# An early padding and a single row number ahead of the first fetch, at the seam between routing and expert stage

### What is the reference?

```python
x = x + conv_block(_ln_c(x))            # depthwise 3x3, bn, relu, prune, pointwise 1x1, bn, relu, prune
t = _to_tokens(x)                       # [16, 784, 128]
# _L0_ffn_ref(_ln_t(t), wg, w0, w1, wo):
gate_logits = jnp.einsum('bsd,de->bse', x, wg)
top_vals, top_idx = jax.lax.top_k(gate_logits, 2)
top_w = jax.nn.softmax(top_vals.astype(jnp.float32), axis=-1)
dense_w = jnp.sum(jax.nn.one_hot(top_idx, 16) * top_w[..., None], axis=-2)
for e in range(16):
    h = jax.nn.silu(x @ w0[e]) * (x @ w1[e])
    out = out + dense_w[..., e:e + 1] * (h @ wo[e])
t = t + out
```

### Which lines change?

Four edits. ScalarE runs one Silu on a 128 x 1 scratch tile behind the image loop, in front of its paddings. SyncE issues its eight paddings in front of its wait for the table (`tbl_done`), where before they came behind the eight early fetches. SyncE reads the row numbers of the first round one at a time: each of the first eight right in front of its fetch, the last four behind them, instead of all twelve in front of the first. And TensorE issues 38 instead of 56 filler products behind the product that makes the table.

```diff
--- before.py
+++ after.py
@@ -88,6 +88,7 @@
         tap_diag = sb("tap_diag", [P, max(PE_TAPS), P])
         par = sb("par", [P, 10])
         eps = sb("eps", [P, 2])
+        silu_set = sb("silu_set", [P, 1])
         bn = sb("bn", [P, 16])
         ones_bf = sb("ones_bf", [P, P], BF16)
         before = sb("before", [P, P], BF16)
@@ -358,6 +359,8 @@
             sp.dma_start(sent[EXPERTS * REGION:, :].rearrange("(p t) c -> p t c", p=P),
                          padrow[:, 0:2 * SPARE, :]).then_inc(spare_done, 16)
 
+            sp.wait_ge(padat_done, 1)
+            pad(sp, mybir.EngineType.SP, 0)
             sp.wait_ge(tbl_done, 1)
 
             def load(s, g, u, loop, at):
@@ -395,11 +398,14 @@
 
             for k in range(2):
                 sp.wait_ge(sent_done[k], 16 * TOP * TPI * EARLY_IMAGES // 2)
-            at = load_table(mybir.EngineType.SP, 0, 0, False)
+            def row_number(u):
+                return sp.value_load(table[0:1, 0, u:u + 1], min_val=0, max_val=EXPERTS * REGION + (SPARE - 1) * PAIR)
+
+            at = []
             for u in range(EARLY):
+                at.append(row_number(u))
                 load(u, 0, u, False, at)
-            sp.wait_ge(padat_done, 1)
-            pad(sp, mybir.EngineType.SP, 0)
+            at += [row_number(u) for u in range(EARLY, SLOTS)]
             for k in range(2):
                 sp.wait_ge(sent_done[k], 16 * TOP * (TPI * BATCH // 2 + (RTILES if k == 0 else 0)))
             sp.wait_ge(pad_done, 16 * EXPERTS)
@@ -631,6 +637,7 @@
             over_images(act, step)
 
 
+            a.activation(silu_set[:, :], eps[:, 0:1], ACT.Silu)
             act.wait_ge(padat_done, 1)
             pad(act, mybir.EngineType.Activation, EXPERTS // 2)
             act.wait_ge(tbl_done, 1)
@@ -1224,7 +1231,7 @@
             for k in range(2):
                 ins = t_.matmul(pair[2][0:1, k, 0:P], tv[:, 4 + k:5 + k], ident[:, :], start=True, stop=True)
             ins.then_inc(tbl_pe, 1)
-            keep_busy(56, 0)
+            keep_busy(38, 0)
             pe.wait_ge(tbl_done, 1)
             pe.wait_ge(w_in, 16 * 3)
 
```

### What does the profiler show before the change?

How to read it: one execution, slowest core, us unless ns; L and a number is a source line. 1 busy time by engine, 2 the same in 40 slices (tenths; PEclk the granted TensorE clock), 3 DMA queues, 4 the chain that set the end, 5 groups by cost and what they waited for, 6 DMA issues and landing times.

```text
span 598.3 us, 14227 instructions
## 1 busy us (share of the span) xinstructions
PE 549.8 (92%) x4113; PEld 469.5 (78%) x4114; DVE 480.9 (80%) x1725; ACT 379.0 (63%) x1047; POOL 422.7 (71%) x443
## 2 busy tenths in 40 slices
PE   8899998989898988768899999999999999999993
PEld 6566555555555555557899999999999999999992
DVE  4599999999999999967677777778787878787784
ACT  3266665666666655441677777777777777777761
POOL 4007777777777777777777777777777777777775
PEclk9999999999999999989999999999999999999998
DMA  6699211111111111113743333363756565555576
GB/s 163 195 307 352 70 54 56 49 49 53 52 51 53 49 49 54 55 52 124 198 121 107 109 101 100 106 202 106 229 151 204 153 197 168 171 195 159 175 271 210
DMA packets 50935, 79.59 MB, mean 133 GB/s; under 512 B 13425, under 2 KB 34929, under 8 KB 50769
## 3 DMA queue, kind: packets, MB, share of 16 engines
q1 hardware_dynamic: 33040, 49.26, 27.6%
q0 software_dynamic: 13504, 27.88, 13.9%
q10 hardware_dynamic: 4352, 1.99, 1.3%
HBM read 40.69 MB, written 38.41 MB: 132 GB/s over the span
## 4 chain that ended last, share of the span: by engine, by line
PE 56%; DVE 28%; issue 8%; ACT 3%; DMA 1%; POOL 1%; DVEq 1%; SPq 1%; POOLq 0%
PE pair L1264 27%; PE pair L1274 16%; DVE acc_x L743 7%; PE pair L1145 4%; PE pair L1257 4%; ACT h L556 3%; DVE mk L760 3%; DVE mk L750 2%; DVE idx L790 2%; PE pair L1136 2%; DVE xpad L727 2%; DVE top L786 2%; PE pair L1237 1%; DVE acc_x L767 1%; DVE hot L798 1%
## 5 line engine op out<-in xcount | busy, mean ns | idle before, releaser
L491 POOL DMA_INDIRECT sent<-rows,slot x192 | 190.2, 990 | 96.8 <-issue 54.9
L507 POOL DMA_INDIRECT result<-yb,acc_x x154 | 152.0, 987 | 49.1 <-issue 41.6
L1264 PE MATMUL pair<-xT_hi,wup_hi 128*128 128x256 f32 x452 | 136.7, 302 | 0.0
L1058 DVE TENSOR_TENSOR acc_x<-xpad,pair 128x512 f32<-128x512 f32 x113 | 77.7, 687 | 63.9 <-ACT xpad L662 62.4
L1264 PE MATMUL pair<-xT_hi,wup_lo 128*128 128x256 f32 x452 | 127.7, 282 | 0.0
L1264 PE MATMUL pair<-xT_lo,wup_hi 128*128 128x256 f32 x452 | 127.6, 282 | 0.0
L1136 PE MATMUL pair<-xpad,tap_diag 128*128 128x392 f32 x320 | 113.4, 501 | 11.2 <-DVE xpad L727 11.2
L1274 PE MATMUL pair<-wo_sb,acc_x 128*128 x904 | 119.0, 274 | 0.1
L1274 PEld LDWEIGHTS pair<-wo_sb,acc_x 128*128 128x128 f32 x904 | 110.3, 191 | 0.3 <-issue 0.3
L1051 DVE TENSOR_TENSOR wup_lo<-w,wup_hi 128x128 fp32r<-128x128 f32 x452 | 102.0, 289 | 3.9 <-ACT wup_hi L646 3.5
L662 ACT ACTIVATE xpad<-pair 128x512 f32<-128x512 f32 x113 | 67.5, 597 | 55.7 <-PE pair L1264 55.2
(11 more groups left out here) (196 smaller groups left out, 824.0 us busy)
## 6 DMA issues: line engine op xcount, KB each, us to landing
rows<-result SPq DMA_DIRECT2D x14, 768.0 KB
acc_x<-sent SPq DMA_DIRECT2D x77, 130.0 KB, 2.1
xres<-in_x SPq DMA_DIRECT2D x16, 392.0 KB, 3.7
padrow<-sent SPq DMA_DIRECT2D x36, 130.0 KB, 2.2
w<-in_L_ffn_w SPq DMA_DIRECT2D x2, 2048.0 KB, 12.6
out_x<-h SPq DMA_DIRECT2D x5, 768.0 KB
sent<-rows,slot POOLq DMA_INDIRECT x192
result<-yb,acc_x POOLq DMA_INDIRECT x154, 2.4
```

Source lines behind the costliest of these rows:

```text
L491: g.indirect_dma_start(out=sent, out_offset=bass.IndirectOffsetOnAxis(ap=to[:, t, c:c + 1], axis=0), in_=from_[:, t, c, :], in_offset=None ...
L507: g.indirect_dma_start(out=result, out_offset=bass.IndirectOffsetOnAxis(ap=xd[v][:, h, P + 1:P + 2].bitcast(I32), axis=0), in_=yb[v][:, h, ...
L1058: v.tensor_tensor(hh[:, (u - 1) % 2, :], sg[:, (u - 1) % 2, :], upP[(u - 1) % 2][:, 1, :], ALU.mult).then_inc(h_done, 1)
L1264: ins = t_.matmul(upP[k][:, c // 2, c % 2 * PAIR:(c % 2 + 1) * PAIR], wp[:, k, chunk], xp[:, k, :, :].rearrange("p h n -> p (h n)"), start ...
```

### How long did it take before?

| | us |
|---|---|
| median of 3 runs | 601.51 |
| lowest, highest | 601.17, 602.50 |
| profiled execution, own time | 600.16 |
| its span | 598.3 |

### What happened to the run time?

Run time went up by 1.2%.

The change made the kernel slower: 606.87 us median of five runs (606.56 to 608.76), against 601.17 us before (598.19 to 602.50). The ratio is 1.012, 95% interval 1.0101 to 1.0139. The profiled execution after has a span of 605.1 us against 598.3 us, 6.8 us more, and a mean granted clock of 0.979 against 0.987.

A forecast was written before the change was run, and what follows sets the result against it. The prediction took the loop as bound by TensorE, after a wait for the ninth pair's rows. Its terms, -1.2 us at the start and +1.1 us given back there, made about -0.1 us: 601.3 us, range 600.2 to 602.1 us.

The forecast's parts named there:

- paddings taken as done when they are issued: Before the first fetch: SyncE's paddings, issued from about 276.25 us in 6.07 us, end at 282.3 us; table done at 282.49 us.
- the fetch queued behind sixteen paddings: Rival at the start of the pair loop: first fetch queued behind sixteen paddings, about 602.2 us; no separate chance given.
- The row number loaded alone: Between finished table and first fetch: loading one number instead of twelve takes away at most 0.88 us.
- The early Silu: ScalarE's table load of 1.28 us moves from the first pair into idle time; credited with 0.4 us.
- Fewer fillers: Behind the table product: 18 fewer fillers, about 1.0 us, free TensorE's queue in time for the earlier fetch.
- The ninth pair that gives the gain back: At the ninth pair: TensorE waits for rows fetched after GpSimd's last sends, landing 304.6 to 304.8 us; gives back 1.1 us.
- the 1.2 us gained: At the start of the pair loop: TensorE runs the first eight pairs about 1.2 us earlier.
- The change of -0.1 us: Whole kernel: -1.2 us at the start and +1.1 us at the ninth pair sum to about -0.1 us.

### Why was the prediction wrong?

**The outcome and its cause.** The kernel became 1.2% slower (606.87 against 601.17 us) because SyncE's eight early padding transfers ran beside ScalarE's eight and were not done when the first fetch of token rows went out: it landed 7.69 us after its issue instead of 2.26, and TensorE began the pair loop 5.56 us later and at half its clock, which cost about another 2 us. With these eight paddings alone put back behind the fetches the fetch landed in 2.51 us and the kernel took 600.87 us (ratio 1.001, interval 0.9997 to 1.0023); with them alone moved forward it took 608.46 us (1.0138, interval 1.0119 to 1.0158). The forecast had been 601.3 us, no change.

**The step that failed: paddings taken as done when they are issued.** The prediction said that SyncE's paddings would be issued by 282.3 us, just as the table is done, and its sum had no term for them. The issue time was right (276.18 + 6.10 = 282.28 us). But issued is not moved: at 283.77 us, when the first fetch went out, 1.56 of the 2.13 MB had been moved, and 0.57 MB were still ahead. It was a rival in the text, the fetch queued behind sixteen paddings, and was sized at about 602.2 us; it cost 5.4 us of landing alone. The volume could be read from before: the eight paddings of ScalarE, 1.07 MB, were still under way after 282 us (0.09 MB of them), so with twice that the engines were unlikely to be free at 283.6 us.

**Paddings still in flight, on either queue.** With eight early paddings, all on SyncE's own queue, and ScalarE's put behind the fetches, the first fetch had 0.10 MB ahead and landed in 3.44 us; the one run took 600.45 us. With all sixteen on ScalarE and SyncE's queue empty of them, the second fetch, issued among them with 0.40 MB ahead, took 6.14 us. The volume ahead does not account for the whole delay. At the 220 GB/s that were moved while the first fetch was under way, 0.57 MB is 2.6 us (an estimate) of the 5.4 lost; by 288 us the two queues had moved about as much (ScalarE's 0.26 MB, SyncE's 0.41), and the fetch landed 3.5 us later still. With the paddings alone moved forward only 0.36 MB stood ahead, and the fetch took 7.67 us all the same. The Trainium skill, page "DMA: Bandwidth & Descriptors", section "Queues, rings and completion order", says that SyncE's and ScalarE's queues are rings on the same 16 engines, that each engine takes turns between rings, and that a transfer's completion signal lands only after every earlier write of that engine, whichever queue it came from. By that rule a fetch can't be signalled before the padding writes ahead of it on each engine have ended, and the two traces with foreign and with own paddings agree with it: when the first fetch landed, ScalarE's queue with its sixteen had moved 1.68 MB, of which 1.33 had been issued ahead of the fetch, and SyncE's own queue with its eight had moved another 0.37 MB behind the 0.97. Neither shows the single engines, so which share of the 7.69 us is turn-taking and which is waiting for writes is argued, not shown.

**A second term that the sum did not have: TensorE's clock.** TensorE idled 8.4 us before the first transposes (1.6 us before the change), the granted clock went to 0.50, 1.2 GHz, and from the first transposes to the ninth pair's the kernel needed 20.86 us instead of 18.98. With 160 fillers instead of 38 the clock was at 1.00 from 282 us on and the same stretch took 18.69 us: 2.17 us is the clock's. So at the ninth pair the change had lost 5.56 + 1.88 = 7.44 us, of which 6.8 us show in the span. The medians are only 5.7 us apart: the profiled execution of before took 600.16 us, 1.0 us below its median, that of after 606.87 us, its median.

**The row number loaded alone: forecast 0.88 us, measured 0.2 us.** The prediction took 11/12 of the 0.96 us of twelve register loads off the path. From the finished table to the issue of the first fetch it took 1.17 us before (282.47 to 283.64). With the lone row number and the paddings put back, it took 1.0 us. A single load took 0.27 us in the median of one run and up to 0.55 us, so twelve in one go for 0.96 us were already cheap, and dividing 0.96 by twelve was wrong. The prediction also gave the single loads no price behind the first fetch: with one in front of each, the eight fetches took 8.66 us to issue instead of 4.00, and with the paddings put back behind them these started 5.4 us later than before, closer to the ninth pair.

**The early Silu: forecast 0.4 us, measured 0.15 to 0.25 us.** The table load did leave the first pair, for 273.22 us, in ScalarE's idle time, as predicted. The first group of down products takes 1.00 us in the chain instead of 1.15, and 0.10 us of issue ahead of it is gone.

**Fewer fillers: no gain, and a risk.** They were expected to free TensorE earlier. With the paddings put back TensorE had nothing to do for 2.7 us, the clock fell (0.53, 0.50, 0.50 and 0.77 in the four microseconds from 287 us on), and the twenty fillers and first twelve products took 2.13 and 1.76 us instead of 1.12 and 1.43. With 56 fillers as well it idled 1.19 us and kept the clock. In time the two kernels can't be told apart from before (1.001 and 0.9995 with intervals of 0.0026 and 0.0036 in width), so this cost is seen in the traces only. In another run an idle time of 3.0 us left the clock alone.

**The ninth pair that gives the gain back: not put to the test.** The prediction expected TensorE to wait at the ninth pair, whose rows are fetched only after GpSimd's last sends, so that the 1.2 us gained would be lost there. Its reading of the kernel before is borne out by the first of the four fetches taken alone (instructions on the tile `padrow`, 300.9 to 301.2 us):

```profile
L366 SPq DMA_DIRECT2D padrow<-sent x1: 354/354/354, 301.0 to 301.0; - x1
...
DMA to landing us min/median/max: 3.8/3.8/3.8
```

It was there at about 304.8 us, and TensorE came at 304.90. But this landing differs from run to run. With eight early paddings on SyncE alone the fetch was issued at 302.03 us and TensorE transposed at 304.7 us without a wait, so it needed 2.7 us at most; with the paddings put back it took 2.1 us. With the paddings put back and 56 fillers TensorE did wait 1.7 us there. After the change the ninth pair played no part, as TensorE came 7.4 us later. So no run shows that a gain of 1.2 us would be given back just there.

**A slip in the sum.** The change of -0.1 us, taken from the 601.51 us before, gives 601.4 and not 601.3 us; that changes nothing in the outcome.

### What carries over to other kernels?

A transfer moved into an idle issue slot still occupies the 16 DMA engines, and its end is not the end of its issue: before moving bulk traffic forward, add its bytes to what the queues still have to move at the time the next latency-bound fetch goes out. Put the small fetch that the busiest engine waits for ahead of bulk writes, and let only so much bulk go early as has drained by then (1.07 MB had here, 2.13 MB had not). And where such a wait opens in front of TensorE, price it with the clock it may cost: 2.2 us here on top of 5.6.

### What did the runs show of the hardware?

Register loads from SBUF got slower beside the paddings. Loads from the tile `table` around 283 us (ns min/median/max), before:

```profile
L315 SPq TENSOR_LOAD <-table x1: 962/962/962, 282.5 to 282.5; - x1
L315 ACTq TENSOR_LOAD <-table x1: 790/790/790, 282.5 to 282.5; - x1
```

after:

```profile
L316 PEldq TENSOR_LOAD <-table x1: 2916/2916/2916, 282.2 to 282.2; - x1
L316 ACTq TENSOR_LOAD <-table x1: 2452/2452/2452, 282.3 to 282.3; - x1
```

and with the paddings alone moved forward:

```profile
L315 SPq TENSOR_LOAD <-table x1: 2571/2571/2571, 283.4 to 283.4; - x1
```

A load of a whole round's numbers takes 0.8 to 1.1 us around 283 us in the kernel before and 2.2 to 2.9 us where both engines issued eight early paddings, on four engines alike. There the lone row number is worth something: 0.88 us on SyncE after the change, against 2.57 us for the twelve. It fits that the paddings moved alone (1.0138) came out no better than the whole change (1.012): from the finished table to the first transposes it took 10.6 us with the paddings alone and 9.3 us after. The two intervals overlap, so the times do not tell these two kernels apart.

The granted clock did not follow the length of the idle time alone: it fell after 2.7 us of idle TensorE in one run and not after 3.0 us in another.
